# Reordering the front of a pass: fill copies, convolutions, Silu groups, chunk loop and decay homes

### What is the reference?

```python
x = x + block0(group_norm(x))   # 32 groups
x = x + block1(group_norm(x))

# block0: z, xBC, dt = u @ in_proj_w.T, dt = softplus(dt + dt_bias)
#   xBC = silu(depthwise_conv3x3(xBC) + conv_b); x, Bm, Cm = split(xBC)   (384, 32, 32 channels)
#   chunked scan over 8 chunks of 128 positions, 12 heads of 32:
#     att = (Cm @ Bm.T) * exp(cs_i - cs_j) * dt_j, causal;  y = att @ x + carried state
#   y = layer_norm(y + D * x) * z;  out = y @ out_proj_w.T
# block1: x_in, delta, Bm, Cm = proj(x); delta = softplus(delta + dt_bias)
#   h_t = exp(delta_t * A) * h_(t-1) + delta_t * x_t * B_t     (192 channels x 16 states)
#   y_t = sum_n h_t * C_t + D * x_t;  out = y @ W_out.T + b_out
```

### What does the change do?

The first four of the eight fills and their copies move forward: fill 0 (both halves of it) is copied at the end of the pass before, fill 2 is made there, and the other copies stand ahead of the second block's softplus parts in their slots. The convolutions stand at slots 2, 3, 6 and 7, and their Silu runs in two groups of two, at slots 4 and 8, with one return to the exp/ln table after each group. The step lengths, their sums, the end of the second half (slot 8 instead of 10) and the chunk loop (slot 11 instead of 13) move up, block 1's projection stays in its slots. The first 11 decays use six homes (banks 0, 1 and 3, and the three buffers) and FRONT_MADE lists how many are made by each slot. Two waits are added for the new sharing of bank 3 and of the copied rows. The diff is shown without its context where that repeats the code above.

```diff
@@ -60,12 +60,13 @@
 
 SLOTS = UNITS
 FILLS = 8
-FILL_AT = (None, None, 1, 1, 1, 1, 2, 2)
-FILL_COPY_AT = (0, 0, 1, 1, 2, 2, 3, 3)
+FILL_AT = (None, None, None, None, 0, 0, 1, 1)
+FILL_COPY_AT = (None, None, 0, 0, 1, 1, 2, 2)
 
 CONV_ORDER = (0, 3, 1, 2)
-CONV_AT = (3, 5, 7, 10)
-IM_AT = (2, 3, 4, 7)
+CONV_AT = (2, 3, 6, 7)
+SILU_AT = (4, 8)
+IM_AT = (1, 2, 3, 4)
 IM_FILLS = (2, 6, 4, 8)
 CONV_BANKS = ((6, 7), (4, 5), (6, 7), (4, 5))
 BC_CONV = 1
@@ -75,15 +76,15 @@
 IMB = (H // 2 + 2) * PW + 1
 STAGE = IML + 2
 BSTAGE = IMB + 2
-SSD_AT = 13
+SSD_AT = 11
 SSD_LAST = 9
 PRE_AT = SSD_AT + 2 * (NCH - 1) + SSD_LAST
-P1_AT = (4, 5, 6, 7)
+P1_AT = (6, 7, 8, 9)
 EARLY_AT = 41
-NORM_AT, FILL0_AT = 46, 47
-CSUM_AT = 7
-
-END_AT = (38, 10)
+NORM_AT, FILL0_AT = 46, 46
+CSUM_AT = 6
+
+END_AT = (38, 8)
 END_STEPS = 4
 
 
@@ -134,25 +135,26 @@
     return i // HU * NB + unit(i)[1]
 
 
-FRONT_UNITS, LEAD_UNITS = 8, 12
-
-
-def decay_bank(i):
-
-    if i < FRONT_UNITS:
-        return (0, 1, None, None)[i % 4]
+FRONT_HOMES = (0, 1, 8, 9, 10, 0, 1, 8, 9, 10, 3)
+
+
+def decay_home(i):
+
+    if i < len(FRONT_HOMES):
+        return FRONT_HOMES[i]
     if i >= 38:
         return i % 2
-    return 6 + i % 2 if 31 <= i < 36 else None
-
-
-DECAY_HOME = [(i % 2 + 8 if i < FRONT_UNITS else i % DRING + 8) if decay_bank(i) is None else decay_bank(i) for i in range(UNITS)]
+    return 6 + i % 2 if 31 <= i < 36 else (i + 1) % DRING + 8
+
+
+DECAY_HOME = [decay_home(i) for i in range(UNITS)]
 DECAY_BEFORE = [max((j for j in range(i - UNITS, i) if DECAY_HOME[j % UNITS] == DECAY_HOME[i])) for i in range(UNITS)]
+FRONT_MADE = (3, 4, 6, 7, 8, 9, 10, 11, 11, 11)
 
 
 def decays_made(s):
 
-    return min(max(min(s + 3, LEAD_UNITS), s + 2), UNITS)
+    return FRONT_MADE[s] if s < len(FRONT_MADE) else min(s + 2, UNITS)
 
 
 LOADS = 2 * NB
@@ -587,10 +589,10 @@
                         sp.wait_ge(scanned.sem, scanned.at(b - 1, LAST_USE[LOADS - 2] + 1))
                     read_block(2, par)
                     read_rows(0, 1)
-                if s == 2:
                     if prev:
                         sp.wait_ge(scanned.sem, scanned.at(b - 1, LAST_USE[LOADS - 1] + 1))
                     read_block(3, par)
+                if s == 2:
                     if prev:
                         sp.wait_ge(hc_ready.sem, hc_ready.at(b - 1, last_of_group(HU, 2) + 1))
                     read_rows(0, 2)
@@ -842,7 +844,6 @@
                                 ins = nc.scalar.activation((bs, cs_)[q][0:NS, t], bank[CONV_BANKS[u][h]][r, 0:HALF // 2],
                                                            ACT.Silu, bias=cb[r, XM:XM + 1])
                     ins.then_inc(conv_done.sem, 1)
-                nc.scalar.preload_act_table_set(EXP_LN)
 
             def copy_fill(n, k):
 
@@ -879,25 +880,23 @@
                 ins.then_inc(row_exp.sem, 1)
 
             def first_block(n, s, step, par, last, again):
-                for k, at in enumerate(FILL_COPY_AT):
-                    if s == at:
-                        copy_fill(n, k)
                 if s == 3:
                     act.wait_ge(dt_ps.sem, dt_ps.at(n, 1))
                     by_half = bank[B_DT][:, :].rearrange("p (c h k) -> p h c k", c=CPH, h=2)
                     for h in range(2):
                         ins = nc.scalar.copy(dtx[:, h * CPH:(h + 1) * CPH, :], by_half[:, 1 - h, :, 0:NH])
                     ins.then_inc(dtx_ready.sem, 1)
-                if s == 4:
 
                     act.wait_ge(dtx_ready.sem, dtx_ready.at(n, 1))
                     step(nc.scalar.activation(dte[:, :, :], dtx[:, :, :], ACT.Abs))
                     nc.scalar.activation(dte[:, :, :], dte[:, :, :], ACT.Exp, scale=-1.0).then_inc(dte_ready.sem, 1)
                     act.wait_ge(dte_ready.sem, dte_ready.at(n, 1))
                     nc.scalar.activation(dtl[:, :, :], dte[:, :, :], ACT.Ln, bias=1.0).then_inc(dtl_ready.sem, 1)
-                for u, at in enumerate(CONV_AT):
-                    if s == at + 1:
-                        copy_conv(n, u)
+                for g, at in enumerate(SILU_AT):
+                    if s == at:
+                        copy_conv(n, 2 * g)
+                        copy_conv(n, 2 * g + 1)
+                        nc.scalar.preload_act_table_set(EXP_LN)
                 if s == CSUM_AT:
                     act.wait_ge(csum_ready.sem, csum_ready.at(n, 1))
                     nc.scalar.activation(lndt[:, :, :], lndt[:, :, :], ACT.Ln).then_inc(lndt_ready.sem, 1)
@@ -910,6 +909,8 @@
                 if c >= 0:
 
                     act.wait_ge(yt_ps.sem, yt_ps.at(n, c + 1))
+                    if c == 0 and last:
+                        act.wait_ge(kept_bc.sem, kept_bc.at(n - 1, 16 * 4))
                     if c >= 2:
                         act.wait_ge(o0_ps.sem, o0_ps.at(n, c - 1))
                     for m in range(XM):
@@ -935,7 +936,7 @@
                 for k in range(K_ALL):
                     if s == PRE_AT + P1_AT[k // 2] + 1:
                         copy_projected(n, k, last)
-                if s == PRE_AT + 5:
+                if s == PRE_AT + P1_AT[1]:
                     softplus_parts(n, 0, step)
 
             def copy_projected(n, k, last):
@@ -1025,10 +1026,17 @@
 
                         for i in range(decays_made(s - 1) if s else 0, decays_made(s)):
                             decay(b, i, end, first)
+                    if first:
+                        for j, at in enumerate(FILL_COPY_AT):
+                            if s == at:
+                                copy_fill(b + 1, j)
                     if scan:
                         second_half(b, s, par, mid_step)
                     if first:
                         first_block(b + 1, s, step, 1 - par, scan, end)
+                    if more and s == FILL0_AT + 1:
+                        copy_fill(b + 2, 0)
+                        copy_fill(b + 2, 1)
                     if scan:
                         for hf in range(2):
                             if s == hf * HU + BATCH * WIDE_BATCHES + 2:
@@ -1043,6 +1051,8 @@
                         finish(b, s, 0, par)
                 assert not first or step.done == ACT_STEPS, step.done
 
+            copy_fill(0, 0)
+            copy_fill(0, 1)
             passes(act, run)
 
         @block.vector
@@ -1172,12 +1182,12 @@
 
             def first_block_soon(n, s, step, par, last, again):
 
-                if s == 5:
+                if s == 4:
                     dve.wait_ge(dtl_ready.sem, dtl_ready.at(n, 1))
                     step(softplus(dtx[:, :, :], dte[:, :, :], dtl[:, :, :], dtu[:, :, :], dt0[:, :, :], step))
                     nc.vector.tensor_tensor(da0[:, :, :], dt0[:, :, :], bc(aneg0[:, :].unsqueeze(1), [P, NCH, NH]),
                                             ALU.mult).then_inc(da_ready.sem, 1)
-                if s == 9:
+                if s == 8:
                     dve.wait_ge(lndt_ready.sem, lndt_ready.at(n, 1))
                     nc.vector.tensor_tensor(ncs[:, :, :], lndt[:, :, :], csum[:, 0, :, :], ALU.subtract).then_inc(ncs_ready.sem, 1)
                     dve.wait_ge(wexp_ready.sem, wexp_ready.at(n, 1))
@@ -1211,7 +1221,7 @@
 
             def first_block_later(n, s, step, par, again):
 
-                if s == 2:
+                if s == 1:
 
                     dve.wait_ge(fill_ps.sem, fill_ps.at(n, 6))
                     for h in range(2):
@@ -1242,9 +1252,9 @@
                     if h:
                         step(channel_stats(x1b[par], 1, 0))
                         channel_moments()
-                if s == PRE_AT + 6:
+                if s == PRE_AT + P1_AT[2]:
                     softplus_piece(n, 0, step)
-                if s == PRE_AT + 7:
+                if s == PRE_AT + P1_AT[3]:
 
                     dve.wait_ge(delta_ready.sem, delta_ready.at(n, 1))
                     dve.wait_ge(p1_copied.sem, p1_copied.at(n, K_XA))
@@ -1522,7 +1532,7 @@
                 for u, at in enumerate(CONV_AT):
                     if s == at:
                         conv(n, u)
-                if s == 6:
+                if s == 5:
 
                     pe.wait_ge(da_ready.sem, da_ready.at(n, 1))
                     pe.wait_ge(fill_copied.sem, fill_copied.at(n, 7))
@@ -1548,6 +1558,9 @@
 
                 c = chunk_at(s, 1)
                 if c >= 0:
+                    if c == 0 and again is not None:
+
+                        pe.wait_ge(scanned.sem, scanned.at(n - 1, len(FRONT_HOMES)))
                     transposed_x(n, c)
                     if c >= 1:
                         from_state(n, c)
@@ -1644,7 +1657,7 @@
                     if end:
                         if scan and s == END_AT[1]:
 
-                            pe.wait_ge(scanned.sem, scanned.at(b, 8))
+                            pe.wait_ge(scanned.sem, scanned.at(b, 7))
                         if not scan and s == END_AT[1]:
 
                             pe.wait_ge(scanned.sem, scanned.at(b - 1, UNITS))
```

(3 more changed lines are left out.)

### What did one profiled run look like?

How to read it: one execution, slowest core, us unless ns; L and a number is a source line. 1 busy time by engine, 2 the same in 40 slices (tenths; PEclk the granted TensorE clock), 3 DMA queues, 4 the chain that set the end, 5 groups by cost and what they waited for, 6 DMA issues and landing times. The chain is left out here.

```text
span 3252.9 us, 56149 instructions
## 1 busy us (share of the span) xinstructions
PE 2584.7 (79%) x20064; PEld 1399.1 (43%) x20064; DVE 2718.1 (84%) x4350; ACT 1938.4 (60%) x4169; POOL 1850.6 (57%) x1620
## 2 busy tenths in 40 slices
PE   2778888887888888888888888888788888878843
PEld 1444535354353534436253443635345363544500
DVE  1358979889898988989888898988889888888987
ACT  1647575574747557475764757566475755747442
POOL 2116556565656656566565656556565655656576
PEclk9989989898989989899998988989898998989866
DMA  1123141421414133141423315142331514224131
GB/s 35 44 67 106 50 143 56 132 90 68 121 56 143 56 122 100 51 138 56 131 68 113 95 54 142 44 141 76 96 99 50 159 40 136 86 76 119 40 115 55
DMA packets 107375, 290.30 MB, mean 89 GB/s; under 512 B 26604, under 2 KB 28248, under 8 KB 107096
## 3 DMA queue, kind: packets, MB, share of 16 engines
q1 hardware_dynamic: 107096, 286.70, 29.4%
HBM read 181.83 MB, written 39.85 MB: 68 GB/s over the span
## 5 line engine op out<-in xcount | busy, mean ns | idle before, releaser
L782 POOL TENSOR_TENSOR hc<-hst,bcrep 128x512 f32<-128x512 f32 x768 | 1210.6, 1576 | 726.5 <-DVE hst L1286 706.8
L1273 DVE TENSOR_TENSOR wr<-durep,bcrep 128x512 f32<-128x512 f32 x768 | 514.4, 670 | 5.4 <-DMA bcrep<-bc_rows 5.4
L1286 DVE TENSOR_TENSOR_SCAN hst<-dec,wr 128x512 f32<-128x512 f32 x320 | 494.2, 1544 | 29.5 <-ACT dec L993 17.3
L993 ACT ACTIVATE bank<-durep,aneg 128x512 f32<-128x512 f32 x304 | 209.3, 689 | 451.0 <-DVE hst L1286 400.6
L877 ACT ACTIVATE ssd<-bank,dtx 128x128 f32<-128x128 f32 x1536 | 439.1, 387 | 14.2 <-PE bank L1340 13.7
L993 ACT ACTIVATE dec<-durep,aneg 128x512 f32<-128x512 f32 x464 | 332.5, 729 | 148.1 <-DVE hst L1286 110.0
L1340 PE MATMUL bank<-xna,wt0a 128*128 128x128 f32 (+2 forms) x1024 | 336.2, 423 | 106.3 <-ACT stage L865 54.4
L1286 DVE TENSOR_TENSOR_SCAN hst<-bank,carry,wr 128x512 f32<-128x512 f32 x240 | 307.3, 1280 | 9.3 <-issue 0.4
L1340 PE MATMUL bank<-ssd,wcv 64*32 64x512 f32 (+1 forms) x6144 | 314.7, 553 | 0.0
L1420 PE MATMUL bank<-ident,csum 128*128 128x128 f32 x1536 | 252.4, 289 | 53.9 <-ACT ssd L877 47.7
L1157 DVE TENSOR_TENSOR ssd<-ssd,bank 128x1536 f32<-128x1536 f32 x128 | 224.4, 1753 | 81.7 <-PE bank L1340 59.0
(11 more groups left out here) (194 smaller groups left out, 4739.0 us busy)
## 6 DMA issues: line engine op xcount, KB each, us to landing
durep<-scratch SPq DMA_DIRECT2D x192, 512.0 KB, 3.8
bcrep<-bc_rows SPq DMA_DIRECT2D x128, 512.0 KB, 4.5
ssd<-stage SPq DMA_DIRECT2D x384, 140.4 KB, 2.9
ssd<-bcst SPq DMA_DIRECT2D x128, 74.4 KB, 2.1
xa<-in_x_dram SPq DMA_DIRECT2D x16, 512.0 KB, 3.7
scratch<-u SPq DMA_DIRECT2D x32, 256.0 KB, 2.1
scratch<-delta SPq DMA_DIRECT2D x32, 256.0 KB, 2.5
out_dram<-x1a SPq DMA_DIRECT2D x16, 512.0 KB, 5.0
```

The source lines that it names most:

```text
L782: nc.gpsimd.tensor_tensor(hc[:, i % CRING, :], hst[:, i % HRING, :], bcrep[:, g, 1, :], ALU.mult).then_inc(hc_ready.sem, 1)
L993: nc.scalar.activation(decay_of(i), durep[:, j % SLOTS_DU, 0, :], ACT.Exp, scale=aneg1[:, g * NB + k:g * NB + k + 1]).then_inc(decay_ready ...
L1273: nc.vector.tensor_tensor(wr[:, i % WRING, :], durep[:, j % SLOTS_DU, 1, :], bcrep[:, g, 0, :], ALU.mult).then_inc(w_made.sem, 1)
L1286: nc.vector.tensor_tensor_scan(hst[:, i % HRING, :], decay_of(i), wr[:, i % WRING, :], carry[:, g:g + 1] if hf else 0.0, ALU.mult, ALU.add ...
```

### How fast was the old version?

| | |
|---|---|
| time, median of 3 | 3258.23 us (3257.82 to 3263.6) |
| profiled execution | 3254.59 us, its span 3252.9 us |
| VectorE (DVE) busy | 2718.1 us, 84% of the span |
| TensorE (PE) busy | 2584.7 us, 79% |
| ScalarE (ACT) busy | 1938.4 us, 60% |
| GpSimd (POOL) busy | 1850.6 us, 57% |
| mean granted TensorE clock | 0.902 |

### What was predicted before the run?

VectorE was taken to bound the kernel; of 8.2 us of its waits (3.5, 2.8 and 1.9) some 5 us would go in each of 15 passes, 75 us, leaving 3183 us, with a range of 3110 to 3245 us.

### Faster or slower?

Run time went down by 1.8%.

The changed kernel takes 3200.77 us (median of 4 runs, 3199.58 to 3202.13), the kernel before 3258.03 us beside it: the ratio is 0.9824, with a 95% interval of 0.9809 to 0.984. That is 57 us, or 3.5 us for each pass. Forecast were 3183 us, 75 us less than before.

What follows compares the result with a forecast made beforehand.

Steps and rivals of the forecast that it cites:

- VectorE bounds the kernel and can win only idle time: Whole pass of about 191 us: VectorE's own work stays the same, so no pass wins more than its idle time.
- some 5 us of the 8.2 us of waits at the convolutions would go: Where the next image's convolutions meet the first scans: some 5 us of VectorE's waits go per pass, 75 us over 15.
- the three waits that the forecast counted on: VectorE's waits per pass: 3.5 us for the step lengths' logarithm, 2.8 for the first attention matrix, 1.9 in the second softplus.
- The reading of the three windows: Three successive 10 us windows at the convolutions: VectorE busy 6.25, 8.83, 7.06 us, waiting 7.9 in 30 for full ScalarE.
- the loop, two slots earlier, hides plain scans behind its own waits: Chunk loop, started two slots earlier: its own waits would hide plain scans; no separate size given.
- halving the table loads matters: ScalarE around Silu: four pairs of table changes become two, saving four loads of 1.28 us, 5.1 us of a pass.
- more homes let decays be made earlier: First scans of a pass: more homes let ScalarE make decays earlier; no separate size given.
- part comes back as new waits: VectorE's waits at the convolutions: part of the 8.2 us returns as new waits, one reason only some 5 us go.
- The strongest way to be slower, Silu in blocks without a decay between them: ScalarE handles two convolutions in one Silu block; scans wait some 2 us more a pass, giving 3288 us; chance of slower 0.14.

### Why was the prediction nearly right in time and wrong in place?

- **The main cause.** The time fell from 3258.03 to 3200.77 us because two things that pay little or nothing alone were done at once. The chain from the fills over the shifted copies and the convolutions to the first attention product was made about 6 us shorter (the front, from a pass's first scan up to that product, takes 49.3 us after the change and 55.4 us in the kernel before with only its loop moved up, with 13 scan units in either), and two scan units were moved behind the chunk loop, where they fill waits. With the chunk loop put back two slots and all else changed, the kernel took 3243.5 us, 0.4% less than before. With the loop alone moved up in the kernel before, it took 3286.8 us, slower than before. With only the early fills undone it took 3256.7 us, so all of the gain hangs on them too: the convolutions then came late, and the scans stood behind the Silu that waited for them.
- **That VectorE bounds the kernel and can win only idle time: right.** Its busy time is 2718.1 us before and 2718.5 us after. The idle time in a pass fell from 19.35 to 15.80 us, and the pass by 3.51 us.
- **That some 5 us of the 8.2 us of waits at the convolutions would go: wrong in place, and too large.** This is the step that failed. The front's idle time fell by only 1.4 us (10.25 to 8.85 us). The 3.5 us wait for the logarithm of the step lengths did go, but the wait for the first attention matrix grew to 3.9 us in the profiled pass and waits for decays came in. The front is as long as its chain on SP, TensorE and ScalarE; VectorE waits there for whatever the chain leaves over. The front became shorter because the chain did, and two units fewer were scanned in it. The rest of the lost idle time, 2.2 us, lay behind the loop: 1.97 to 0.41 us at the last chunk, 2.88 to 2.21 us in the tail. Over the whole run the three waits that the forecast counted on, for the logarithm, the first attention matrix and the softplus, fell by 30 us and not by 75 us. Two waits behind the loop, for the group variances and the last gate, which it put at nothing, fell by 55 us (64.3 to 9.3 us), and waits for decays took 29 us back. That the sum came near the forecast is luck. The reading of the three windows also ran two places together: VectorE's 7.9 us of idle time there ended with ScalarE for 3.7 us (the logarithm and what follows it) and 0.9 us (a decay), and with TensorE for 2.8 us, so ScalarE being full was a part of it; the 1.9 us in the softplus lie at 622 us, outside those windows. A waits table of one stretch named where VectorE stood still, but not which of those holes would close.
- **That the loop, two slots earlier, hides plain scans behind its own waits: wrong.** The loop's stretch is 72.04 us before and 72.07 us after, with the same 14 units. What hides the scans are the waits after the loop, for the last gate (32.0 us over the run before, 2.7 us after) and the group variances (32.3 and 6.6 us); with the loop alone put back they were 31.9 and 38.6 us, and with the loop alone moved up in the kernel before 2.7 and 6.6 us.
- **That halving the table loads matters: right, for about half of their time.** 5.1 us of loads a pass fell away. With the loads put back alone, the pass grew by 2.4 us and the kernel took 3241.7 us, 41 us more than with the whole change. The rest would, as ScalarE's waits suggest, only have filled time in which it waits for a convolution: 1.99 us between the two Silu of the second group.
- **That more homes let decays be made earlier: no effect on the time.** With the old homes and the old schedule of the decays the kernel took 3200.6 us, as with the whole change.
- **That part comes back as new waits: right.** ScalarE now stands at the fill copies at the end of a pass, so the next pass's first decay is late: VectorE waits 18.6 us for decays in a bank over the whole run, where it waited 0.3 us before.
- **The strongest way to be slower, Silu in blocks without a decay between them: its mechanism showed, and was too small.** The waits for decays in SBUF grew from 17.3 to 27.6 us over the run, 0.7 us in each pass, where 2 us a pass were priced. It stayed small because the fills are early: with them alone undone these waits were 72.7 us, 3.7 us a pass more than before, and the gain was gone.

### What carries over to other kernels?

When two streams share the engines, cut a period at fixed landmarks and count the units of the filling stream in each piece. A piece that keeps its length when units are taken out of it is held by a chain; moving work out of it helps only if the chain is shortened as well, and shortening the chain helps little unless work leaves. Test such a change in both halves: here one half alone brought 0.4%, the other alone cost 0.9%, and both gave 1.8%.

### What did the runs show of the hardware that was not expected?

- Issuing a group of copies on one queue took longer than one copy took to land. Eight copies of 74 or 140 KB took about 5 us to issue (5.58, 4.96 and 11.53 us for 8, 8 and 16 in the changed kernel), while one landed in 3.1 or 3.6 us (medians). A group that starts late therefore ends late. Where a convolution waited for copies, the 16 DMA engines were busy as well (1.03 of a 10 us window), so whether the issue or the transfer set the end stays open.
- A late input cost TensorE twice. With the early fills undone, after a 3.1 us wait for the copies a convolution of 96 matmuls took 8.18 us instead of 5.38 us, with a granted clock of 0.77 in that window, the mean of stretches at 1.2 and at 2.4 GHz.
- Some scans with a decay in SBUF took up to 2.14 us, others 1.2 us. In the timeline of the kernel before, 116 of the 464 with a decay in SBUF took over 1.8 us; of the 304 with a decay in a bank none took over 1.28 us. After the change 88 of 448 were long, with the old homes 87 of 464, so the homes aren't what made them fewer. Laid over GpSimd's timeline, each of the 116 long ones had GpSimd busy beside it for about half its time or more; the 152 scans with a decay in SBUF that ran with GpSimd idle all took less than 1.3 us. The Trainium skill ("SBUF — State Buffer", section "Who interferes with whom") says that a VectorE instruction with two SBUF inputs contends with a GpSimd instruction that reads SBUF. The counts agree with it; no run here took GpSimd's work away, so the cause itself wasn't shown.
